# The last two groups of stage A, copied by channels instead of by groups

## What was changed

Groups 22 and 23 (the last two) leave the lists of whole groups and become shared: for each, ScalarE copies the 96 partitions of the own channels, and VectorE the other 32 partitions. Both count the copy on their own semaphore, and the waits use the new counts.

```diff
-A_ACT = [at for at in range(NA) if at % 2 == 0 or at == NA - 3]
-A_DVE = [at for at in range(NA) if at not in A_ACT]
+A_SHARED = [NA - 2, NA - 1]
+A_ACT = [at for at in range(NA - 2) if at % 2 == 0 or at == NA - 3]
+A_DVE = [at for at in range(NA - 2) if at not in A_ACT]
+ACT_COPIES, DVE_COPIES = len(A_ACT) + len(A_SHARED), len(A_DVE) + len(A_SHARED)
...
                     act.activation(third, src[BLOCK:], ACT.Copy).then_inc(act_copied, 1)
+                for at in A_SHARED:
+                    act.wait_ge(a_done, n * NA + (at + 1))
+                    act.activation(evict_views(A_ORDER[at])[0], bank_a(at)[0:BLOCK].rearrange("p (s j) -> p s j", s=A_ROWS),
+                                   ACT.Copy).then_inc(act_copied, 1)
...
-                act.wait_ge(act_copied, (n + 1) * len(A_ACT))
-                act.wait_ge(dve_copied, (n + 1) * len(A_DVE))
+                act.wait_ge(act_copied, (n + 1) * ACT_COPIES)
+                act.wait_ge(dve_copied, (n + 1) * DVE_COPIES)
...
-                dve.wait_ge(act_copied, (n + 1) * len(A_ACT))
-                dve.wait_ge(dve_copied, (n + 1) * len(A_DVE))
+                for at in A_SHARED:
+                    dve.wait_ge(a_done, n * NA + (at + 1))
+                    dve.tensor_copy(evict_views(A_ORDER[at])[1], bank_a(at)[BLOCK:].rearrange("p (s j) -> p s j", s=A_ROWS)).then_inc(dve_copied, 1)
+                dve.wait_ge(act_copied, (n + 1) * ACT_COPIES)
+                dve.wait_ge(dve_copied, (n + 1) * DVE_COPIES)
```

More of the change, by code:

```diff
@@ L661, in forward @@
                     if at in (EARLY - 1, EARLY + 1):
-                        dve.wait_ge(act_copied, n * len(A_ACT) + EARLY // 2)
-                        dve.wait_ge(dve_copied, n * len(A_DVE) + EARLY // 2)
+                        dve.wait_ge(act_copied, n * ACT_COPIES + EARLY // 2)
+                        dve.wait_ge(dve_copied, n * DVE_COPIES + EARLY // 2)
                         lo, hi = (0, INNER[0]) if at < EARLY else (INNER[1], SIZE)
@@ L795, in stage_a @@
                         if at % 2 == 0:
-                            pe.wait_ge(act_copied, n * len(A_ACT) + (at // 2 - 1))
+                            pe.wait_ge(act_copied, n * ACT_COPIES + (at // 2 - 1))
                         else:
-                            pe.wait_ge(dve_copied, n * len(A_DVE) + (at // 2 - 1))
+                            pe.wait_ge(dve_copied, n * DVE_COPIES + (at // 2 - 1))
                     elif end_of is not None and at == AHEAD + 1:
```

## The computation

```python
xf = jnp.fft.rfft2(x, axes=(1, 2), norm='ortho')          # x: (4, 128, 128, 768) f32
xf = xf.reshape(B, H, W // 2 + 1, 8, 96)
xr, xi = xf.real, xf.imag
o1r = relu(einsum('bhwni,nio->bhwno', xr, w1[0]) - einsum(..., xi, w1[1]) + b1[0])
o1i = relu(einsum('bhwni,nio->bhwno', xi, w1[0]) + einsum(..., xr, w1[1]) + b1[1])
o2r = einsum('bhwni,nio->bhwno', o1r, w2[0]) - einsum(..., o1i, w2[1]) + b2[0]
o2i = einsum('bhwni,nio->bhwno', o1i, w2[0]) + einsum(..., o1r, w2[1]) + b2[1]
o = softshrink(stack([o2r, o2i]), 0.01)
out = jnp.fft.irfft2(complex(o), s=(H, W), axes=(1, 2), norm='ortho') + x
```

## The kernel as it stood

| | |
|---|---|
| time, median of 3 runs | 5054.24 us (5045.23 to 5054.7) |
| the profiled execution, its own time | 5048.19 us |
| span of the profile | 5046.4 us |
| granted TensorE clock, mean | 0.993 |
| TensorE matmul busy | 4878.2 us (97%) |
| VectorE busy | 3829.9 us (76%) |
| ScalarE busy | 3005.9 us (60%) |
| GpSimd busy | 1511.3 us (30%) |

### Its profile

How to read it: one execution, slowest core, us unless ns; L and a number is a source line. 1 busy time by engine, 2 the same in 40 slices (tenths; PEclk the granted TensorE clock), 3 DMA queues, 4 the chain that set the end, 5 groups by cost and what they waited for, 6 DMA issues and landing times.

```text
span 5046.4 us, 113165 instructions
## 1 busy us (share of the span) xinstructions
PE 4878.2 (97%) x40000; PEld 4718.3 (93%) x40000; DVE 3829.9 (76%) x6159; ACT 3005.9 (60%) x5409; POOL 1511.3 (30%) x905
## 2 busy tenths in 40 slices
PE   6999999999999999999999999999999999999997
PEld 6999999999999999999999999999999999999996
DVE  5777777777777777777777777777777778777776
ACT  4556665556655566655566555665556665556653
POOL 3033223332233322233322333223332223332230
PEclk8999999999999999999999999999999999999998
DMA  5044333444234442334433344423444233443333
GB/s 115 1 106 106 74 70 83 94 106 91 59 79 91 106 106 64 70 85 102 106 75 74 79 93 106 88 64 77 91 106 96 66 70 87 106 106 75 74 77 88
DMA packets 1699718, 430.28 MB, mean 85 GB/s; under 512 B 1698848, under 2 KB 1698976, under 8 KB 1699104
## 3 DMA queue, kind: packets, MB, share of 16 engines
q1 hardware_dynamic: 1696768, 421.83, 37.9%
q10 hardware_dynamic: 2336, 0.59, 0.1%
HBM read 220.84 MB, written 201.33 MB: 84 GB/s over the span
## 4 chain that ended last, share of the span: by engine, by line
PE 74%; SPq 12%; DVE 7%; issue 4%; DMA 2%; ACT 0%; DVEq 0%; ACTq 0%
PE psum L807 13%; PE psum L892 13%; PE psum L822 10%; PE psum L853 9%; PE psum L876 8%; SPq L373 8%; PE psum L839 5%; PE psum L870 5%; SPq L398 4%; PE psum L902 3%; PE psum L903 3%; PE psum L904 3%; DMA b_rows<-L_conv_b 2%; DVE mixed L686 2%; DVE spectrum L694 1%
## 5 line engine op out<-in xcount | busy, mean ns | idle before, releaser
L573 ACT ACTIVATE sums_high<-psum 128x512 fp32r<-128x512 f32 x768 | 457.9, 598 | 722.5 <-PE psum L892 722.5
L533 ACT ACTIVATE excess<-psum,over 128x768 f32<-128x768 f32 (+1 forms) x544 | 481.4, 885 | 645.9 <-PE psum L876 534.5
L822 PE MATMUL psum<-w_whole,whole 128*128 128x192 f32 x4160 | 797.5, 335 | 33.4 <-ACT whole L496 12.0
L853 PE MATMUL psum<-mats,mixed 128*128 128x128 f32 x6272 | 761.0, 276 | 57.0 <-DVE mixed L686 57.0
L853 PEld LDWEIGHTS psum<-mats,mixed 128*128 128x128 f32 x6272 | 739.0, 192 | 74.1 <-DVE mixed L686 74.0
L822 PEld LDWEIGHTS psum<-w_whole,whole 128*128 128x128 f32 x4160 | 685.4, 197 | 97.1 <-issue 70.9
L686 DVE COPY mixed<-psum 128x768 f32<-128x768 f32 (+1 forms) x512 | 475.3, 928 | 392.0 <-PE psum L822 308.1
L876 PE MATMUL psum<-w2t,hidden 128*128 128x192 f32 x4160 | 763.0, 327 | 0.0
L892 PE MATMUL psum<-mats,spectrum 128*128 128x128 f32 x6144 | 744.3, 275 | 5.3 <-DVE sums_low L748 4.6
L807 PEld LDWEIGHTS psum<-mats,x 128*128 128x128 f32 x6144 | 702.9, 193 | 41.7 <-issue 16.3
L807 PE MATMUL psum<-mats,x 128*128 128x128 f32 x6144 | 708.1, 276 | 33.1 <-DVE x L614 17.2
(11 more groups left out here) (76 smaller groups left out, 7453.3 us busy)
## 6 DMA issues: line engine op xcount, KB each, us to landing
x<-x SPq DMA_DIRECT2D x736, 192.0 KB, 2.8
out<-x SPq DMA_DIRECT2D x736, 192.0 KB, 2.5
x<-x SPq DMA_DIRECT2D x736, 64.0 KB, 2.6
out<-x SPq DMA_DIRECT2D x736, 64.0 KB, 2.2
x<-x SPq DMA_DIRECT2D x32, 144.0 KB, 2.7
out<-x SPq DMA_DIRECT2D x32, 144.0 KB, 2.3
w2t<-L_conv_w SPq DMA_DIRECT2D x124, 36.0 KB, 1.8
x<-x SPq DMA_DIRECT2D x64, 48.0 KB, 2.3
```

What stands on the lines that cost most here:

```text
L822: last = pe.matmul(bank_b(s, k), whole[s % 2][:, k // 2, :, k % 2], w1_whole[par][:, :, :].rearrange("p r o -> p (r o)"), start=opens and ...
L853: last = pe.matmul(out[tile], flat[:, tile * SIZE:(tile + 1) * SIZE], mat(FH), start=True, stop=True)
```

## Measured

Run time stayed within half a per cent, down by 0.22%.

The changed kernel takes 5037.7 us (median of 20 runs) where the kernel before takes 5048.61 us in the same session. The ratio is 0.9978, with a 95% interval of 0.9971 to 0.9985: about 11 us are gone, or 0.22%. One of the 20 runs took 6224.84 us at a granted clock of 0.751, where the others had 0.991 to 0.994; the ratio leaves it out, and the median of the other 19 is 5037.41 us.

A forecast was written before the change was run, and what follows sets the result against it. The prediction took TensorE (97% busy) to bound the kernel, so only its idle time counts. It took 25 units x 0.42 us = 10.5 us off 5054.24 us and forecast 5043.5 us, range 5035 to 5054 us.

The forecast's parts named there:

- What bounds the end of stage A: At the layers' start TensorE idles 0.42 us for ScalarE's gather, which waits for VectorE's second copy of the last group.
- Both engines carry the tail: End of stage A: ScalarE copies 96 channels of the last two groups, VectorE, idle 0.58 us before, the 32 channels.
- The order of the two ends: Last copies of stage A: ScalarE would end at about 2392.63, VectorE at about 2392.47.
- ScalarE's two copies: 96 channels of the last two groups: two copies of 0.6 us from 2391.42, ending at about 2392.63.
- What the earlier end is worth: Before the layers: the later end, 2392.63, is 0.42 us ahead of 2393.05, so nearly the whole wait goes.
- The sum: Over the run, 25 units x 0.42 us = 10.5 us gained, about 0.2% of 5054.24 us.
- The six long waits: 6 units wait 12.0 us, about 2 us each, on a later gather; read as loop turns, nothing expected back.
- The way to the other side: ScalarE and VectorE reading one PSUM bank stretch ScalarE's copies by 0.4 us each: about 5067 us; slower chance 0.06.

## Looking back

### Why the prediction was right

The main cause of the 11 us: TensorE no longer waits about 0.45 us at the start of the layers in 25 of the 32 units. What it waited for is the gather, ScalarE's copy from `spectrum` that the first matmul of the layers reads, and the gather waited for the last copy of stage A. The proof is the changed kernel with one extra copy of ScalarE, which makes the gather late again and leaves the rest of the change in place: TensorE's wait came back to 11.5 us in 25 units and the time to 1.0003 of the kernel before (0.9993 to 1.0012), while the change stands at 0.9978 (0.9971 to 0.9985).

Times "after the late stage F began" count from the first of the matmuls that TensorE still makes for the unit before, between stage A and the layers.

- *What bounds the end of stage A.* The prediction said that TensorE's wait at the first matmul of the layers hangs on the gather, and the gather on VectorE's two copies of the last group in a row. Right: in the profile after, the last copy ends 1.13 us after the late stage F began in place of 1.67, and the 11.2 us of this wait are gone from TensorE's matmuls.
- *Both engines carry the tail.* The prediction counted on VectorE's idle 0.58 us for a share of the second last group (22) and on ScalarE for the larger part of the last two. Right, and both groups have to be shared: with the last group alone shared the kernel took 1.0014 of the time before (ScalarE's third copy in a row ended at 1.85 us after the late stage F began), and with the second last group alone shared 1.0007 (VectorE's copies ended at 1.73 us).
- *The order of the two ends.* It said that ScalarE would end last, 0.16 us behind VectorE. Measured: 0.15 us.
- *ScalarE's two copies.* It had them one after the other at 0.6 us each, to end at 1.25 us after the late stage F began. This was mis-sized: they took 1.08 us together and ended at 1.13 us, since the second began before the first had ended.
- *What the earlier end is worth.* It put the whole difference of the two ends, 0.42 us, down as gain. That was too much: the gather began 0.04 us behind VectorE's last copy before and begins 0.11 us behind ScalarE's now, so an end that came 0.54 us sooner brought 0.47 us. With the last copy cut into three pieces the copies ended at the predicted 1.25 us, and the layers began only 0.35 us sooner than before. The two errors went in opposite directions, and that 0.42 us came so near to the measured 0.47 us is in part luck.
- *The sum.* 25 units x 0.42 us = 10.5 us was forecast; 25 x 0.47 us = 11.75 us follows from the trace, and the medians differ by 5048.61 - 5037.7 = 10.9 us. From 5054.24 us the sum gives 5043.7 us and not the 5043.5 us that were forecast. That time was 5.8 us high because it was counted from the median of three runs, 5054.24 us, and the kernel before took 5048.61 us in the session of the comparison. The range held it. Between "faster by over 0.2%" (0.52) and "within 0.2%" (0.42) the runs do not decide: 0.22% has an interval from 0.15% to 0.29%.
- *The six long waits.* The prediction expected nothing back from six units with waits of about 2 us, which it read as waits for a later gather at turns of the loop. They were 12.0 us and are 11.5 us, so nothing to speak of came back, but not for the reason read from the row: that later gather ended 3.25 us after the late stage F began before the change and ends at 2.77 us now, and in these units the layers began at 3.33 to 3.95 us before and at 3.37 to 3.92 us now. So neither gather sets that start. In both traces such units lie about 620 us apart (starts at 689, 1310 and 1929 us before the change), which is four units of 155 us, and the loop turns once in four units; that the turn causes them was not tried.
- *The way to the other side.* The prediction named a slowdown from two engines that read one PSUM bank at the same moment. It did not come: in the kernel with the second last group alone shared the two copies from one bank overlap (VectorE 221.66 to 222.35, ScalarE from 222.08) and take 0.69 and 0.60 us, and in the changed kernel the medians are 0.687 and 0.590 us, against 0.693 and 0.595 us for copies of the same sizes in the kernel before, where one engine has a bank to itself. The Trainium skill, page "PSUM — Partial Sum Buffer", section "PSUM bank collisions raise a hardware error", says that two engines may use one bank at the same time as long as they are in different quadrants of 32 partitions. Here ScalarE reads partitions 0 to 95 and VectorE 96 to 127, and the trace agrees with it: no copy was stretched.

### What to carry to other kernels

When two engines share a stage by turns, look at its last items: the path ends with the engine that is later, and splitting the last two items by partitions can end both at nearly the same time (here 0.15 us apart). Check both queues before you split only the very last item: with that alone, ScalarE's copy stood behind two others and the kernel took 1.0014 of the time before. Here a wait that recurs once in a unit turned into time at about its idle length times the units, 0.47 us x 25. But idle time ahead of a matmul need not be the whole wait: with three of the last copy's four rows left out, so that the gather came another 0.23 us sooner, the second matmul of the layers began another 0.22 us sooner and the kernel took 0.9968 of the time before, though the trace of the changed kernel shows next to no idle time of TensorE's matmuls there. In that kernel the weight load of the first matmul waited for the gather too, and the second matmul followed the first at 0.28 us, against 0.16 us where the gather came early enough.

### What the runs showed of the hardware beyond expectation

ScalarE's copies do not always cost their own duration. In the changed kernel two copies of 96 x 512 that were ready and stood one behind the other took 1.08 us for 2 x 0.59 us, in all 32 units, and with an extra copy put between them three began at 221.69, 222.19 and 222.67, 0.49 us apart. Copies that alternate between 96 and 32 partitions began 0.61 us apart, with no overlap (222.88, 223.49 and 224.10 with the last group alone shared; a gap of 0.012 us behind the copy of 96 partitions in all 416 pairs of the kernel before). With the last copy cut into three pieces the copies took only 0.12 us more in all, where 0.47 us had been expected from durations of single copies. The Trainium skill, page "ScalarE: Activation LUTs", section "What ACT_TABLE_LOAD costs", says that activations back to back overlap by about 93 ns. The copies of equal partitions agree with it (0.59 - 0.49 = 0.10 us); the alternating ones show none. What of the two forms prevents the overlap was not isolated.
